# Layer start split by tile: statistics, root and transpose of the first tile apart from the second's

## What was changed

- Loads of x: one block pair of tile 0 is issued first on each of the two issuing engines, the identity table goes to ScalarE's queue behind it, and the pairs of tile 1 follow the attention weights.
- The statistics, the root and the shift are done with 4 columns for tile 0, then with 4 columns for tile 1. Tile 1's ten small instructions stand between the rest of tile 0 and the first rotation, its normalisation between the two rotations.
- TensorE turns tile 1 after both projections and the value product, rather than between the projections.
- Tile 1's rest goes to GpSimd, which reads a copy that ScalarE makes of the turned tile (GpSimd's source is in on-chip memory, not in the accumulator banks). The first up product waits for that copy and for the rounded one, not for the rest.
- The sigmoid's affine step (0.5 t + 0.5) is ScalarE's. All scores come ahead of the copies of the values, and the copies of tile 0 come behind the second tile's two copies.
- VectorE takes the eight largest of each group ahead of the first expert unit's product, and the second unit's product behind the whole routing of tile 0.
- A branch for the late rotation is added but not used: both of its indices are in TURNED_BY_VECTOR.

```diff
@@ sync
-            for n in range(NTB // QB // 2):
-                sp.dma_start(x_all[...n...], ...).then_inc(x_in[n], 16)
-            sp.dma_start(tab[:, 0:C_HEAD], table[:, 0:C_HEAD]).then_inc(id_in, 16)
+            load_x(0)
             sp.dma_start(wa_raw[:, :], attn_w).then_inc(wa_in, 16)
-            sp.wait_ge(x_in[1], 16)
+            load_x(2)
+            load_x(3)
             sp.dma_start(tab[:, C_HEAD:C_END], ...).then_inc(tab_in, 16)
@@ tensor
             project(0)
-            turn_x(1)
             project(1)
             pe.wait_ge(wa2_done, 2)
             values_in(0)
+            turn_x(1)
...
             def up(m):
                 if m == 0:
-                    pe.wait_ge(x2_done, NT)
+                    pe.wait_ge(x1_done, NT)
+                    pe.wait_ge(xt_kept, 1)
@@ scalar
+            def keep_turned():
+                act.wait_ge(xt_done, NT)
+                act.activation(chain[:, CHAIN - 1, :], XB[1][:, :], ACT.Copy).then_inc(xt_kept, 1)
...
+            root(0)
+            normalise(0)
             act.wait_ge(wa_in, 16)
             act.activation(wa[:, 0, :], wa_raw[:, :], ACT.Copy).then_inc(wa1_done, 1)
-            act.wait_ge(shift_done, 1)
-            for i in range(NT):
-                normalise(i)
             keep_x(0)
+            root(1)
             act.activation(unused[:, 1:2], eps[:, :], ACT.Silu)
+            normalise(1)
+            split_expert(0)
+            split_expert(1)
+            scores_out(0)
+            round_qk(0, 0)
+            keep_turned()
             keep_x(1)
-            for e in range(EARLY_SPLITS):
-                split_expert(e)
-            round_qk(0, 0)
             values_out(0)
             round_qk(0, 1)
+            tanh(0)
@@ gpsimd
+            def rest_x():
+                pool.wait_ge(x1_done, NT)
+                pool.wait_ge(xt_kept, 1)
+                pool.tensor_tensor(xs[:, 1, T:2 * T], chain[:, CHAIN - 1, :], raw(xs[:, 0, T:2 * T]), ALU.subtract).then_inc(x2_done, 1)
...
-            for n in range(EARLY_SPLITS):
-                split_expert(n)
-                rest_qk(0, n)
+            split_expert(0)
+            rest_qk(0, 0)
+            split_expert(1)
+            rest_x()
+            rest_qk(0, 1)
@@ vector
-            (statistics, ten small instructions and normalisation of all eight blocks)
-            rest_x(0)
+            measure(0)
+            spread_of(0)
+            for piece in ROOT:
+                piece(0)
+            normalise(0)
+            measure(1)
+            rest_x(0)
+            spread_of(1)
+            for piece in ROOT:
+                piece(1)
             rope(0)
-            rest_x(1)
+            normalise(1)
             rope(1)
             open_route(0)
+            first_eight(0)
             times_up(0)
-            first_eight(0)
             compare_groups(0)
             group_mask(0)
-            times_up(1)
             first_four(0)
             find_fourth(0)
+            times_up(1)
```

More of the change, by code:

```diff
@@ L64 @@
 SPLIT_LEAD = 3
+TURNED_BY_VECTOR = (0, 1)
 SPLIT_SOONER = {7: 2, 8: 2, 9: 6}
 EARLY_SPLITS = 2
-X_ORDER = 0, 2, 1, 3
 WARM_FIRST, WARM_VAR, WARM_SHIFT, WARM_TURNED = 8, 3, 0, 1
@@ L299, in program @@
         std_done = sem("std_done")
+        half_done = sem("half_done")
         shift_done = sem("shift_done")
@@ L302, in program @@
         xt_done = sem("xt_done")
+        xt_kept = sem("xt_kept")
         x1_done = sem("x1_done")
@@ L306, in program @@
         th_done = sem("th_done")
+        sc_done = sem("sc_done")
         proj_done = sem("proj_done")
@@ L439, in store, with load_x @@
                 sp.dma_start(out[:, b * QB:(b + 1) * QB, :], x_all[:, b * QB:(b + 1) * QB, :]).then_inc(stored, 16)
-            for n in range(NTB // QB // 2):
+            def load_x(n):
                 sp.dma_start(x_all[:, n * QB:(n + 1) * QB, :], x[:, n * QB:(n + 1) * QB, :]).then_inc(x_in[n], 16)
-            sp.dma_start(tab[:, 0:C_HEAD], table[:, 0:C_HEAD]).then_inc(id_in, 16)
+            load_x(0)
             sp.dma_start(wa_raw[:, :], attn_w).then_inc(wa_in, 16)
-            sp.wait_ge(x_in[1], 16)
+            load_x(2)
+            load_x(3)
             sp.dma_start(tab[:, C_HEAD:C_END], table[:, C_HEAD:C_END]).then_inc(tab_in, 16)
@@ L449, in _ @@
             sp.dma_start(rbias[:, :], router_b.rearrange("(a c) -> a c", a=1).broadcast_to([P, E])).then_inc(rbias_in, 16)
+            sp.wait_ge(tab_in, 16)
             load_experts(1)
@@ L763, in split_expert, with root @@
                 act.activation(wm[:, :, 0, e, :], staged(e), ACT.Copy).then_inc(w1_done, 1)
+            def keep_turned():
+                act.wait_ge(xt_done, NT)
+                act.activation(chain[:, CHAIN - 1, :], XB[1][:, :], ACT.Copy).then_inc(xt_kept, 1)
+            def root(i):
+                t = slice(i * NA, (i + 1) * NA)
+                act.wait_ge(var_done, i + 1)
+                act.activation(tmpb[:, t], var[:, t], ACT.Sqrt, bias=eps[:, :]).then_inc(std_done, 1)
             def normalise(i):
+                act.wait_ge(shift_done, i + 1)
                 for a in OWN[i][0]:
@@ L775, in round_qk @@
                 if i:
-                    act.wait_ge(turned, n + 1)
+                    act.wait_ge(turned, sum(1 if k in TURNED_BY_VECTOR else 3 for k in range(n + 1)))
                     act.wait_ge(stack_done, 2 * (n + 1))
@@ L780, in round_qk, with keep_late @@
                 act.activation(qk1[:, n, :], late[:, 2 * n, :] if i else ropea[:, n, :], ACT.Copy).then_inc(qk1_done, 1)
+            def keep_late(col):
+                act.wait_ge(proj_done, 4 + col + 1)
+                act.activation(late[:, col, :], YB[:, :], ACT.Identity, bias=bias[:, col:col + 1]).then_inc(late_done, 1)
             def keep_stack(n):
@@ L797, in read_early, with banked, scores_out @@
                 act.activation(out, src, func, **kw).then_inc(turn_used, 1)
+            def banked(i, n):
+                k = (3, 1)[n]
+                a = i * NA + 3 * n
+                return a, k, VB[n][:, 0:k * (D + E)].rearrange("p (a c) -> p a c", a=k)
+            def scores_out(i):
+                for n in range(2):
+                    a, k, src = banked(i, n)
+                    act.wait_ge(logit_done, 2 * i + n + 1)
+                    act.activation(sc[:, a:a + k, :], src[:, :, D:D + E], ACT.Tanh, scale=0.5).then_inc(th_done, 1)
+                act.wait_ge(th_done, 2 * (i + 1))
+                t = slice(i * NA, (i + 1) * NA)
+                act.activation(sc[:, t, :], sc[:, t, :], ACT.Copy, scale=0.5, bias=0.5).then_inc(sc_done, 1)
             def values_out(i):
-                for n, k in enumerate((3, 1)):
-                    a = i * NA + 3 * n
+                for n in range(2):
+                    a, k, src = banked(i, n)
                     act.wait_ge(logit_done, 2 * i + n + 1)
-                    src = VB[n][:, 0:k * (D + E)].rearrange("p (a c) -> p a c", a=k)
-                    act.activation(sc[:, a:a + k, :], src[:, :, D:D + E], ACT.Tanh, scale=0.5).then_inc(th_done, 1)
                     act.activation(V[:, a:a + k, :, 0:HD], src[:, :, 0:D].rearrange("p a (h d) -> p a h d", h=HEADS), ACT.Copy).then_inc(v_ready, 1)
@@ L861, in keep_y @@
                     act.activation(yt[:, c:c + n], YB[:, c:c + n], ACT.Identity, bias=bias[:, BO:BO + 1]).then_inc(y_done, 1)
-            for n in range(NTB // QB // 2, NTB // QB):
-                act.dma_start(x_all[:, n * QB:(n + 1) * QB, :], x[:, n * QB:(n + 1) * QB, :]).then_inc(x_in[n], 16)
+            act.dma_start(x_all[:, QB:2 * QB, :], x[:, QB:2 * QB, :]).then_inc(x_in[1], 16)
+            act.dma_start(tab[:, 0:C_HEAD], table[:, 0:C_HEAD]).then_inc(id_in, 16)
             act.dma_start(bias[:, :], biases).then_inc(bias_in, 16)
@@ L867, in _ @@
             act.activation(unused[:, 0:1], eps[:, :], ACT.Sqrt)
-            act.wait_ge(var_done, 1)
-            act.activation(tmpb[:, :], var[:, :], ACT.Sqrt, bias=eps[:, :]).then_inc(std_done, 1)
+            root(0)
+            normalise(0)
             act.wait_ge(wa_in, 16)
             act.activation(wa[:, 0, :], wa_raw[:, :], ACT.Copy).then_inc(wa1_done, 1)
-            act.wait_ge(shift_done, 1)
-            for i in range(NT):
-                normalise(i)
             keep_x(0)
+            root(1)
             act.activation(unused[:, 1:2], eps[:, :], ACT.Silu)
+            normalise(1)
[4 more added lines that the diff above has]
+            keep_turned()
             keep_x(1)
-            for e in range(EARLY_SPLITS):
-                split_expert(e)
-            round_qk(0, 0)
             values_out(0)
             round_qk(0, 1)
+            tanh(0)
             act.wait_ge(bias_in, 16)
@@ L885, in _ @@
                 m = unit_at.get(s)
-                if m is not None:
+                if m:
                     tanh(m)
@@ L892, in _ @@
                 if s == -1:
+                    scores_out(1)
                     values_out(1)
```

(66 more changed lines are left out.)

## What the kernel has to compute

```python
xn = (x - mean(x)) / sqrt(var(x) + 1e-5)            # x: 32 x 256 x 128, so 4 x 256 x 128 per core
q, k, v = xn @ Wq.T + bq, xn @ Wk.T + bk, xn @ Wv.T + bv
q, k = rope(q), rope(k)                             # 16 heads of 8
attn_out = softmax(q @ k.T / sqrt(8)) @ v @ Wo.T + bo
scores = sigmoid(xn @ router_w.T)                   # 32 experts
sfc = scores + router_bias                          # 2 best of 4 groups by their top-2 sums, then top 4 experts
w = 2.5 * scores[top4] / (sum(scores[top4]) + 1e-20)
moe = sum_over_top4(w * down_e(silu(gate_e(xn)) * up_e(xn))) + shared_expert(xn)
out = x + attn_out + moe
```

## Baseline

| what | us |
| --- | --- |
| median of three runs | 159.51 |
| profiled execution, its own time | 159.53 |
| its span, slowest core | 157.7 |
| busy: TensorE, VectorE, GpSimd, ScalarE | 143.7, 118.0, 99.1, 92.6 |
| rest of the second tile on VectorE (L1022), one | 0.68 |
| GpSimd subtraction 128x512 (L933), one | 1.28 to 1.29 |
| ScalarE rounded copy 128x512 (L771), one | 0.60 |
| attention maxima on VectorE (L1126), 32 in all | 39.0 |
| TensorE busy in the stretch 120 to 150 us | 29.45 |

### One profiled run, no edit

The page is one execution under the profiler, slowest core; times in us unless marked ns, Lnnn a source line. Parts: engine busy times, 40 slices in busy tenths (PEclk is TensorE's granted clock), DMA queues, the critical chain, the costliest instruction groups (busy, mean ns, idle before and its releaser), DMA issues.

```text
span 157.7 us, 3718 instructions; the slowest of 8 cores (155.9 to 157.7 us)
## 1 busy us (share of the span) xinstructions
PE 143.7 (91%) x973; PEld 90.6 (57%) x973; DVE 118.0 (75%) x275; ACT 92.6 (59%) x162; POOL 99.1 (63%) x102
## 2 busy tenths in 40 slices
PE   5989898899779898989989999999999999999992
PEld 4757675566434434635546575666757566666551
DVE  0667789899899988895887969678697979445213
ACT  3086697152934343767785757887474756757621
POOL 2223753373879953566488686999857686876600
PEclk9999999999999999999999999999999999999999
DMA  4768940005975799847022405132250605000001
GB/s 116 172 197 274 303 141 0 0 17 133 233 240 143 178 231 254 175 119 178 23 76 61 134 5 133 37 97 73 68 133 8 198 5 133 5 0 0 0 4 67
DMA packets 8167, 17.20 MB, mean 109 GB/s; under 512 B 2052, under 2 KB 3332, under 8 KB 8020
## 3 DMA queue, kind: packets, MB, share of 16 engines
q1 hardware_dynamic: 7716, 16.70, 39.4%
q10 hardware_dynamic: 432, 0.27, 0.5%
HBM read 14.63 MB, written 2.23 MB: 107 GB/s over the span
## 4 chain that ended last, share of the span: by engine, by line
PE 57%; DVE 23%; issue 11%; DMA 3%; ACT 2%; DVEq 1%; POOL 1%; SPq 0%; ACTq 0%; POOLq 0%
PE MB L633 8%; DVE MX L1126 6%; PE MSB L613 5%; PE UB L494 5%; PE GB L494 4%; PE GB L496 4%; PE GB L495 4%; PE UB L496 4%; PE UB L495 4%; PE YB L494 3%; PE YB L496 3%; PE YB L495 3%; DMA x_all<-x 3%; PE MB L639 2%; PE MSB L618 2%
## 5 line engine op out<-in xcount | busy, mean ns | idle before, releaser
L965 POOL TENSOR_TENSOR chain<-chain,WB 128x512 f32<-128x512 f32 x32 | 40.9, 1285 | 13.7 <-DVE chain L1172 12.8
L1126 DVE TENSOR_REDUCE MX<-MSB 128x4 fp32r<-128x1024 f32 x32 | 39.0, 1219 | 0.0
L816 ACT ACTIVATE PT<-MSB 128x1024 f32<-128x1024 f32 x32 | 32.6, 1020 | 9.6 <-PE MSB L618 9.6
L832 ACT ACTIVATE chain<-GB 128x512 f32<-128x512 f32 x27 | 16.1, 597 | 26.9 <-PE GB L496 26.9
L1162 DVE SCALAR_TENSOR_TENSOR chain<-chain,GB 128x512 f32<-128x512 f32 x27 | 18.5, 687 | 13.5 <-ACT chain L832 13.3
L613 PE MATMUL MSB<-K,Q 24*128 24x256 f32 x128 | 16.1, 324 | 5.9 <-DVE MX L1126 4.0
L613 PEld LDWEIGHTS MSB<-K,Q 24*128 24x128 f32 x128 | 10.1, 183 | 19.3 <-issue 19.3
L1172 DVE SCALAR_TENSOR_TENSOR chain<-chain,UB 128x512 f32<-128x512 f32 x27 | 18.6, 688 | 1.9 <-PE UB L496 1.9
L960 POOL TENSOR_TENSOR qk<-chain,qk 128x512 fp32r<-128x512 f32 x14 | 18.1, 1295 | 2.7 <-ACT qk L852 2.6
L633 PE MATMUL MB<-PT,V 128*9 128x256 f32 x256 | 16.8, 380 | 0.5 <-ACT PT L816 0.3
L494 PE MATMUL UB<-xs,wm 128*128 128x512 f32 x34 | 16.4, 481 | 0.6 <-DVE chain L1169 0.4
(11 more groups left out here) (174 smaller groups left out, 276.1 us busy)
## 6 DMA issues: line engine op xcount, KB each, us to landing
WB<-wide SPq DMA_DIRECT2D x32, 256.0 KB, 4.2
stage<-moe_w SPq DMA_DIRECT2D x2, 768.0 KB, 11.9
spill<-qk SPq DMA_DIRECT2D x6, 256.0 KB, 5.6
wd<-moe_w SPq DMA_DIRECT2D x1, 1088.0 KB, 12.6
Q<-NM SPq DMA_DIRECT2D x64, 1.0 KB
K<-spill SPq DMA_DIRECT2D x4, 192.0 KB
Q<-spill SPq DMA_DIRECT2D x4, 192.0 KB
WB<-moe_w SPq DMA_DIRECT2D x1, 640.0 KB, 5.2
```

The source lines that it names most:

```text
L816: act.activation(PT[:, u % 2, hp, :], MSB[:, 2:4, :].rearrange("p e c -> p (e c)"), ACT.Exp, scale=1.0 / float(np.sqrt(np.float32(HD)))).t ...
L965: pool.tensor_tensor(chain[:, m % CHAIN, :], chain[:, m % CHAIN, :], WB[:, wide_slot(m), routed_rank[m] % 2, :], ALU.mult).then_inc(c_done, 1)
L1126: v.tensor_reduce(place, MSB[:, 0:2, :].rearrange("p e (q c) -> p e q c", q=QB), AX.X, ALU.max, negate=True).then_inc(mx_used, 1)
```

## A guess before measuring

One chain, mostly VectorE's, was taken to bound the kernel where the change acts. First maxima 1.3 us sooner plus 0.2 to 0.3 us from tile 1's affine step summed to 1.5 us: 158.0 us, range 156.9 to 159.2 us.

## On the chip

New time over old: 1.0146, so slower.

The changed kernel took 162.02 us (median of four runs, 161.07 to 162.34) against 159.75 us for the kernel before on the same chips: a ratio of 1.0146 with a 95% interval of 1.0121 to 1.0171. It is slower, where 158.0 us was forecast and 159.2 us was the upper end of the range. Single executions of any of these kernels run some per cent slower, with cores of one die at a lower granted clock (one of the four before took 168.87 us; the other three have a median of 159.51 us); they are in the medians given but in no ratio and in no count of cores.

What follows compares the result with a forecast made beforehand.

Steps and rivals of the forecast that it cites:

- tile 0's shift ready near 7.3 us: Tile 0's statistics: its second pair of x comes about 2 us forward, since each queue loads one pair first.
- tile 0's rounded copy and projections about 2 us sooner: Behind tile 0's shift, ahead of the first rotation: rounded copy and projections were to come about 2 us sooner.
- the first rotation near 12.4 us: VectorE, behind tile 1's small instructions: first rotation starts 0.7 us sooner than the 13.13 us before.
- The 2.4 us for tile 1's small instructions: VectorE ahead of the first rotation: tile 1's small instructions cost about 2.4 us of mostly fixed latency.
- the rest of tile 0, taken to end at 10 us: VectorE ahead of tile 1's small instructions: the rest of tile 0 was to be done near 10 us.
- the first maxima 1.8 us sooner at most and took 1.3 us: End of VectorE's first stretch: 0.8 + 0.3 + 0.7 us at most; 1.3 us taken because Q and K copies gain less.
- tile 1's affine step give 0.2 to 0.3 us in the loop: VectorE-bound loop: tile 1's affine step leaves it, another 0.2 to 0.3 us gained.
- GpSimd's extra work: Q and K copies: GpSimd gains 1.3 us of work, so the copies should gain only 0.5 to 1 us.
- The warning that was written down: Before attention: GpSimd's rest and ScalarE's extra copies delay it, kernel takes 160.5 us; slower by over 0.5% had chance 0.07.

## Looking back

### Why the prediction was wrong

- **Main cause.** The change runs the small statistics and root instructions twice, and VectorE must do tile 1's between the rest of tile 0 and the first rotation. That lasts 2.5 us (11.43 to 13.95 us on a typical core). Tile 1's normalisation, which stands behind the first rotation, then comes so late that TensorE is idle 1.0 to 1.2 us ahead of tile 1's transposes and again 0.7 us ahead of the first up product (the second of the first expert unit's two input products), and on some cores its granted clock falls to 1.2 GHz behind that, for up to 7 us. The time is the slowest core's, and one such core is enough. With the loads of the kernel before, the two chains gave 161.72 us and one chain for both tiles 159.87 us, level with the kernel before (ratio 1.001): 1.85 us of the loss. Most of that is the clock: with the two chains kept, the same loads and the first idle stretch filled by three products that nobody reads, no clock fell and the kernel took 160.18 us. With the new loads and that stretch filled it took 160.89 instead of 162.02 us.
- **The forecast had tile 0's shift ready near 7.3 us, 2 us sooner through the loads: right on six cores** (7.0 to 7.5 us), wrong on the two that became the slowest. Their first pair of x came at 5.5 and 5.75 us, and their shift was ready at 8.9 and 9.4 us. On the others the loads were the smaller part: with the loads of the kernel before and the split kept, the median core had its shift at 7.8 us, against 7.3 us with the new loads and 9.0 us before the change. With only one pair of x first on each of the two issuing engines, the attention weights behind it on one and the identity table on the other, the first statistics started later than 5 us on 10 of 32 cores (four kernels profiled); with two pairs first on each engine they never did, in another 32. Each single pair of kernels that differ in the loads alone has overlapping intervals (1.0146 and 1.012; with the idle stretch filled 1.0078 and 1.0035), so the size, 0.3 to 0.7 us, is not settled.
- **The forecast had tile 0's rounded copy and projections about 2 us sooner: the step that failed first.** Before the transposes TensorE had eight and three warming products in its list, which nobody reads, and on a typical core they ran to 9.59 us; the transposes started at 9.43 us, against 9.37 us before. With three of these products taken away the transposes started at 7.66 us and the first rotation at 12.94 instead of 14.05 us on that core, and the kernel took 161.39 us. The profile before showed those products up to the transposes; they were not counted as work in the way.
- **The forecast had the first rotation near 12.4 us, 0.7 us sooner: it started at 13.0 to 15.0 us**, against 12.0 to 13.1 us before. The 2.4 us for tile 1's small instructions was sized nearly rightly (2.5 us). What they were laid upon was wrong: the rest of tile 0, taken to end at 10 us, ended at 11.5 us on the typical core. The product that the rotation reads was complete at 12.13 us, so 1.8 us of the chain stood on the path. Nor did the earlier projections save the step: with three warming products fewer the rest of tile 0 ended at 10.07 us, the small instructions took 2.9 us, and the rotation started at 12.94 us, still 0.3 us later than before the change.
- **The forecast had the first maxima 1.8 us sooner at most and took 1.3 us: on the typical core they came 0.9 us later** (26.94 against 26.05 us). The part behind the first rotation was nearly right: from there to the first maxima this core gained 0.5 us (12.89 against 13.41 us), where the forecast had 0.6 us. From the first to the second maxima it lost 0.3 us again (3.89 against 3.55 us), where the third up product waited 1.03 us for the second unit's product, which the change puts behind the whole routing.
- **The forecast let tile 1's affine step give 0.2 to 0.3 us in the loop.** It was not tried by itself. The span less the start of the second maxima is 126.9 to 127.7 us before and 127.0 to 127.6 us after, so no gain stands out there from the spread of the cores.
- **GpSimd's extra work was priced at its own length, not at what it does beside VectorE.** Tile 1's rest stands ahead of the rest of Q on GpSimd, which so started at 20.37 us on the typical core against 18.46 us before, 1.9 us later, where the second rotation ended 1.3 us later. Beside GpSimd's subtractions three routing instructions of 0.29, 0.18 and 0.29 us took 0.43, 0.66 and 0.85 us, 1.2 us in all more than usual; before, two others lost 0.6 us. None of the three ran beside tile 1's rest itself: the one of 0.66 us ended with the rest of Q that it had pushed back, the other two with the subtractions for expert weights that the kernel before has too. In the kernel with one chain for both tiles, a routing instruction of 0.29 us took 1.26 us and ended together with a GpSimd subtraction. The Trainium skill, "SBUF — State Buffer", "Who interferes with whom", says that a VectorE instruction with two on-chip inputs and a GpSimd instruction that reads on-chip memory exclude each other for a whole instruction, and the later one waits. The traces agree for these instructions; the clearest is a two-input one of 0.17 us that took 1.06 us beside GpSimd's first subtraction, when tile 1's small instructions were put ahead of the rest of tile 0.
- **The clock was put at nothing**, and with it the fact that the slowest of eight cores is a draw of its own. The slowest core's clock fell in three of four runs of the changed kernel. With the loads of the kernel before, two cores had the same two idle stretches of 1.21 and 0.68 us; one kept 2.4 GHz and took 16.80 us from the first rotation to the second maxima, the other fell to 1.2 GHz and took 18.83 us. The Trainium skill, "TensorE: Matmul & The Clock Gate", "Part 1", says that the gate goes by recent activity, counted in windows that run free of the kernel's start; that would make it a matter of where the holes fall, and the traces, in which a varying set of cores is hit, fit it.
- The warning that was written down, ScalarE's extra copies and GpSimd's rest holding up attention, came near the time with 160.5 us but did not name the main cause: with all of these kept and the statistics back in one chain, the time was level with the one before. They are not free, though: in that kernel the typical core stayed 0.7 us longer (157.6 against 156.9 us over nine and 18 executions). On the core looked at, part of it is slower routing, and TensorE waited 0.41 us for the rest of Q behind tile 1's rest; the remainder was not taken apart.
- **Open:** the idle stretch of 0.7 us alone brought no clock down (one core of 112, to 0.989, with the first stretch filled), and one of 1.2 to 1.3 us alone did not either (none of 72, with one chain). Both together did, on some cores. The first stretch without the second was not tried.

### What to carry to other kernels

Splitting a chain by tile brings the first half forward, but on an engine that works its list in order the second half's fixed cost lands in the middle of the first tile's path: lay the new instructions on the time at which their predecessor really ends, and look first for what already fills the engine downstream, filler products included. Before moving work so that TensorE waits in a new place, look at the granted clock of every core and at the slowest core, not at a typical one: filling a hole of 1 us with products that nobody reads, which gives none of its length back, was worth 1.1 to 1.5 us through the clock. Work moved to GpSimd is not free where VectorE runs small instructions with two inputs beside it.

### What the runs showed of the hardware that was not expected

- A TensorE that was idle for 1.21 us and, 1.4 us later, for 0.68 us ran at half the clock for about 7 us on one core. In another kernel of the same kind two cores had the same 1.21 and 0.68 us, and one fell while the other kept 2.4 GHz. With a first hole of 1.8 to 2.9 us and one of 0.3 to 0.8 us close behind it, all eight cores fell in all four runs (165.53 us).
- A VectorE instruction of 0.17 us with two inputs took 1.06 us while a GpSimd subtraction of 1.27 us ran; 16 instructions that take the largest eight, with one input each, took 1.19 us together beside another, against 1.18 us before the change with GpSimd mostly idle.
- In tile 1's small instructions the first reciprocal started 0.68 us after the start of the instruction it waits for (12.23 to 12.91 us), where the same pair for tile 0 took 0.27 us from start to start (5.92 to 6.19 us). The idle time of 0.51 to 0.52 us is there on all eight cores. GpSimd was idle then; the traces do not say why.
- The first pairs of x (128 KB each) let the statistics start at 3.7 to 4.7 us on every core while two pairs were issued first on each issuing engine. With one pair first on each, 336 KB of weights right behind it on one engine and the identity table of 80.5 KB on the other, 10 of 32 cores started them at 5.2 to 6.8 us: core 5 in all four profiles, others in some. Which of the two loads does it was not tried.
